# A two-layer graph network on one core: the order of GpSimd and ScalarE in the dense stage, and what the first gathers wait for

## The chip, the cores and the metric

The kernel runs on one core of one Trainium2 chip. A core has five engines with queues of their own: PE (TensorE, matmuls), ACT (ScalarE), DVE (VectorE), POOL (GpSimd) and SP (SyncE, which here only issues transfers). Each engine takes its instructions strictly in the written order, and engines meet at semaphores: an instruction may wait until a counter has reached a value. The metric is the time of one execution in microseconds on the device, as the median of several.

## The reference, cut to what matters

There are 6250 nodes with 128 features and 100000 edges with 128 features. All of it is float32.

```python
agg = segment_sum(edge_attr, dst)                       # stage 1: edge sums
h = relu(layernorm(x))                                  # stage 2: dense
h = relu(concat([h, agg]) @ W1 + b1)
h = relu(h @ W2 + b2)
h = h @ W3 + b3
x1 = x + layernorm(h) * ln_w + ln_b
xl = relu(layernorm(x1))                                # the attention's own stream
for l in range(2):                                      # stages 3 and 4
    xn = layernorm(xl); q, k, v = projections of (xn, pos, degree)
    a = segment_softmax(q[dst] . k[src] / 4)            # 8 heads of 16
    xl = xl + segment_sum(a * v[src]) @ Wo + bo
    xl = xl + gelu(layernorm(xl) @ W1 + b1) @ W2 + b2
out = x1 + xl
```

## The kernel before

The program has four stages, one after the other: the edge sums, the dense stage, and two attention layers, the first of which also makes the queries, keys and values (K|V) of the second.

**The dense stage** goes over the nodes in 13 units of four tiles of 128 nodes (the last has one tile). A unit needs four steps of a pipeline, so in one step each engine works on up to four units, called `a`, `c`, `d` and `e` from the newest to the oldest. A unit has four buffers' worth of names, by its number modulo four: `xb` (input rows), `z`, `xo`, `xob`, `hid` and so on, all cut from one big SBUF tensor, `arena`. In the profile all of them read `arena`, so a step is told by its line. The way of one unit through the stage is:

- `h1`, `h2`, `o` on PE (L1445 twice, L1450): the three layers of the perceptron, each but the last followed by a ReLU on ACT (`h1_sb`, `h2_sb`, L1500) that takes it from PSUM;
- DVE adds the bias (L1590) and takes mean and variance (`stats`, L1561 to L1570). POOL raises the variance to the power -0.5 (`rstd`, L1406) and makes the shift (L1408). ACT normalises the four tiles (`z1`, L1511). This trio occurs three times in a unit, with the numbers 1, 2 and 3. The powers are called `rstd1`, `rstd2`, `rstd3`;
- POOL multiplies by `ln_w` (the product, `zw`, L1431) and adds the input row (the addition, `x1`, L1417). Then come `stats2`, `rstd2`, `z2` (the ReLU'd stream) and `stats3`, `rstd3`, `z3`;
- PE transposes `z3` (L1440), ACT copies that (`xt_sb`, L1500), PE makes q, k and v tile by tile (L1462, L1463), DVE adds the degree's part (L1581), and SP stores q into SBUF (`queries`) and K|V into DRAM (`kv_rows`).

In a step POOL does, in this order: the addition of `d`, `rstd2` of `d`, a row added to the input of `c` (L1411), `rstd1` of `c`, `rstd3` of `d`, the product of `c`. ACT does: `h2_sb` of `c`, `xt_sb` of `e`, the first norm of `a`, `z2` of `d`, a copy, `z1` of `c`, `z3` of `d`, `h1_sb` of `a`, and it clears `agg`.

**The attention** goes over the edges in steps of 128, four steps to a quad. Per step POOL issues one indirect DMA (L2123), which gathers the K|V rows of 128 source nodes into one of 32 slots at the start of `arena`. Eight quads fill the slots, and then a quad's slots are free when DVE has weighed its values (L2270). PE spreads the queries to the edges (L2205) and sums the messages (L2214). After the dense stage every engine calls `dense_done`, which waits for all steps of all units on four engines and for all four kinds of transfer. After layer 0 POOL waits for `out`, which counts the stores of K|V and of q together.

Of the kernel before, what the change touches and what calls it, by code (L numbers as in the profile page):

```python
# [76 lines left out]

UNIT, BUFS = 4, 4
UNITS = -(-NT // UNIT)
UPS = FF // P  # L80
# [62 lines left out]
def gnn_kernel(nc, A, out):  # L143
# [7 lines left out]
    with ctx:  # L151
# [181 lines left out]
        area = Area(arena[:, :])  # L333
        z, t_sb, xo, xob, xb, hid = [], [], [], [], [], []
        for b in range(BUFS):
            z.append(area.take(4 * D).rearrange("p (t d) -> p t d", t=4))
            t_sb.append(area.take(4 * P))
            xo.append(area.take(4 * D).rearrange("p (t d) -> p t d", t=4))
            xob.append(area.take(4 * D).rearrange("p (t d) -> p t d", t=4))
            xb.append(area.take(4 * D).rearrange("p (t d) -> p t d", t=4))  # L340
            hid.append(area.take(FF // P * 4 * P))
        h1_t = [hid[b][:, 0:512] for b in range(BUFS)]
# [510 lines left out]
        def dve_between(dve, n):  # L853
            if n == 0:
                dve.wait_ge(s_degsum, 1)
                dve_degree_mean(dve)
            if n == 1:
                dve.wait_ge(s_degsum, 2)
                dve_degree_variance(dve)
            if n == 2:  # L860
                dve_degree(dve)


# [420 lines left out]

        TRANSFERS = {"loaded": 1, "saved": 1, "kept": 1, "out": 2}
        move_sem = {(name, b): sem(f"rows_{name}{b}") for name in TRANSFERS for b in range(BUFS)}
# [75 lines left out]


        def sp_between(sp, n):
            if n == 3:
                sp_attention_table(sp)

        def sp_dense(sp):
            def load(u):
                b, t = u.b, u.t  # L1370
                if u.again:
                    sp.wait_ge(*done("pool", "x1", u, 1))
                rows, p = u.rows(x)
                sp.dma_start(xb[b][0:p, 0:t, :], rows).then_inc(move_sem["loaded", b], 16)

            def project(u):

                sp.wait_ge(*done("dve", f"qkv{u.t - 1}", u))
                sp.sem_inc(Z.turn, 1)
                if not final_unit(u):  # L1380
                    sp.dma_start(u.nodes(q_all), qkv[u.b][:, 0:u.t, 0:D]).then_inc(move_sem["out", u.b], 16)
                sp.dma_start(u.rows(kv_dram[0])[0], qkv[u.b][:, 0:u.t, D:3 * D]).then_inc(move_sem["out", u.b], 16)

            def step(a, _, __, d, e):
                if a:
                    load(a)
                if d:
                    sp.wait_ge(*done("pool", "x1", d))
                    sp.dma_start(d.rows(x1_dram)[0], xo[d.b][:, 0:d.t, :]).then_inc(move_sem["saved", d.b], 16)
                    sp.wait_ge(*done("act", "z2", d))  # L1390
                    sp.dma_start(d.nodes(xcur), xob[d.b][:, 0:d.t, :]).then_inc(move_sem["kept", d.b], 16)
                if e:
                    project(e)
            return step
# [6 lines left out]
        def pool_dense(pool):  # L1401
# [96 lines left out]
        def act_dense(act):  # L1498
# [22 lines left out]
            def mlp_step(a, c, d, e):  # L1521
# [14 lines left out]
                if c:  # L1536
                    normalise(c, 1, xob, z)
                if d:
                    normalise(d, 3, xob, z)
                if a:  # L1540
                    act.wait_ge(*done("pe", "h1", a))
                    move(a, 0, h1_t[a.b], ACT.Relu, bias=cols_0[:, 0:1])
                    act.activation(a.nodes(agg), ones_f[:, 0:1].unsqueeze(1).to_broadcast([P, a.t, D]), ACT.Copy, scale=0.0
                                   ).then_inc(unit_sem("act", a), 1)
                if e and final_unit(e):
                    act.wait_ge(*done("dve", f"qkv{e.t - 1}", e))
                    act.dma_start(e.nodes(q_all), qkv[e.b][:, 0:e.t, 0:D]).then_inc(move_sem["out", e.b], 16)

# [89 lines left out]

        UPDATE_TRANSFERS = {"own": (1, 1), "x1": (0, 1), "kept": (1, 1), "out": (2, 0)}

# [77 lines left out]
        class Updates:  # L1718
# [37 lines left out]
            def rest(self):  # L1756
# [7 lines left out]
                self.eng.wait_ge(Z.added, (self.l + 1) * AT_STEPS)  # L1764
                for r in range(1, 2 * SPAN):
                    for gap in gaps:
# [17 lines left out]
        def sp_update(sp, l):  # L1784
            def stages(r, u):
# [17 lines left out]
                if r == SLOT["send"] and u.more:  # L1803

                    sp.wait_ge(*u.done("dve", f"qkv{u.t - 1}"))
                    sp.sem_inc(Z.turn, 1)
                    sp.dma_start(u.rows(kv_dram[l + 1]), u["qkv"][:, :, D:3 * D]).then_inc(update_move["out", u.b], 16)
                    if u.b != 2:
                        sp.dma_start(u.nodes(q_all), u["qkv"][:, :, 0:D]).then_inc(update_move["out", u.b], 16)
            return stages  # L1810
# [78 lines left out]
        def act_update(act, l):  # L1889
# [18 lines left out]
            def stages(r, u):  # L1908
# [24 lines left out]
                if u.more:  # L1933
# [5 lines left out]
                    if r == SLOT["send"] and u.b == 2:  # L1939
                        act.wait_ge(*u.done("dve", f"qkv{u.t - 1}"))  # L1940
                        act.dma_start(u.nodes(q_all), u["qkv"][:, :, 0:D]).then_inc(update_move["out", u.b], 16)
            return stages

        def dve_update(dve, l):
# [383 lines left out]
        def _(dve):  # L2328
# [4 lines left out]
            run_units(dve, dve_dense(dve), dve_between)  # L2333
            stage_first(dve)
            dve.wait_ge(s_nt_in, 16)
# [35 lines left out]
        def _(pool):  # L2371
# [6 lines left out]
            run_units(pool, pool_dense(pool), pool_between)  # L2378
            dense_done(pool)
            for l in range(LAYERS):  # L2380
                pool_attention(pool, l)
                if l + 1 < LAYERS:
                    for b in SETS:
                        pool.wait_ge(update_move["out", b], update_moves("out", b, l + 1))

# [36 lines left out]
```

## Time and profile before

| what | us |
|---|---|
| three timed runs | 3510.33, 3540.03, 3506.07 (median 3510.33) |
| the profiled execution, its own time | 3524.41 |
| its span, from the first to the last instruction | 3522.7 |

| stage | from to (us) | PE busy | ACT busy | DVE busy | POOL busy | PE clock |
|---|---|---|---|---|---|---|
| edge sums | 0 to 343 | 298.89 | 227.56 | 289.63 | 183.15 | 0.98 |
| dense | 343 to 516 | 132.55 | 112.82 | 92.40 | 92.05 | 0.89 |
| layer 0 | 516 to 2050 | 978.96 | 722.83 | 833.44 | 762.81 | 0.79 |
| layer 1 | 2050 to 3522.7 | 922.81 | 698.90 | 750.96 | 763.75 | 0.79 |

The clock is the mean share of full speed that was granted to TensorE: 1.0 is 2.4 GHz, 0.5 is 1.2 GHz. In a row of the timeline the first two numbers are the start and the duration in us, and a bracket at the end tells how long the engine sat idle before it and what ended that. "remote" and "another core or an unknown queue" mean that the profile knows of no engine of this core that ended a wait, and "issue" that it shows no wait at all.

### The profile page before, as it was taken

Reading aid. Unit: us, or ns where it says so; the run is one execution under the profiler, and the core shown is the slowest. Engines: PE = TensorE matmul, PEld = TensorE weight load, DVE = VectorE, ACT = ScalarE, POOL = GpSimd, SP = SyncE. Lnnn points to the kernel's source line nnn. Section 1 sums busy time; section 2 is a strip of 40 time slices with the busy share of each in tenths; the row PEclk is TensorE's granted clock in tenths of the full one; section 3 lists DMA queues with packets and bytes.
Section 4 is the critical chain, followed back from the end, with each engine's and each line's share of the span. In section 5 each row is a group of like instructions: output and inputs, shape, how many; then the busy total and the mean of one; then the engine's idle time right before and its main releaser. Section 6 shows DMA issues by size and latency. Waiting matters only on the chain.

```text
span 3522.7 us, 61210 instructions
## 1 busy us (share of the span) xinstructions
PE 2333.2 (66%) x13853; PEld 1998.0 (57%) x13854; DVE 1966.4 (56%) x7182; ACT 1762.1 (50%) x4914; POOL 1801.8 (51%) x1967
## 2 busy tenths in 40 slices
PE   7989774666666666666666745665666656666567
PEld 6988333555555555555555535565555555555556
DVE  7888543455555555555555624555555545555455
ACT  6766763344545454444444433454554545445454
POOL 5553555555555554544555245555555555555551
PEclk9999986777888888878788866787887888788888
DMA  7876332223232323222232122233222222222221
GB/s 211 247 213 189 105 120 83 81 80 89 83 89 84 88 83 86 83 86 84 84 89 85 49 85 79 78 86 86 83 83 84 85 83 84 81 86 84 84 84 37
DMA packets 200500, 339.85 MB, mean 96 GB/s; under 512 B 39750, under 2 KB 114307, under 8 KB 200208
## 3 DMA queue, kind: packets, MB, share of 16 engines
q0 software_dynamic: 80208, 216.22, 21.7%
q1 hardware_dynamic: 118976, 119.62, 11.0%
q14 instruction: 223, 1.83, 0.2%
q8 instruction: 69, 1.13, 0.1%
q10 hardware_dynamic: 1024, 1.06, 0.1%
HBM read 304.40 MB, written 20.71 MB: 92 GB/s over the span
## 4 chain that ended last, share of the span: by engine, by line
another core or an unknown queue 17%; issue 12%; PE 11%; DVE 8%; ACT 5%; DVEq 3%; ACTq 0%; DMA 0%; SPq 0%
PE bank L2214 4%; DVE aggregate L2262 2%; ACT arena L2144 2%; PE bank L1830 2%; PE bank L1836 2%; PE bank L2190 1%; DVE arena L2270 1%; PE bank L2205 1%; DVEq L2251 1%; DVE arena L2283 1%; DVE arena L2297 1%; DVEq L2262 1%; ACT L1911 1%; DVE arena L2312 1%
## 5 line engine op out<-in xcount | busy, mean ns | idle before, releaser
L2123 POOL DMA_INDIRECT arena<-kv_rows,idx_stage x1612 | 1526.6, 947 | 1424.3 <-DVE arena L2270 885.8
L2214 PE MATMUL bank<-arena 128*128 128x136 f32 x3328 | 701.8, 359 | 681.8 <-DVE aggregate L2262 573.9
L2214 PEld LDWEIGHTS bank<-arena 128*128 128x128 f32 x3328 | 589.1, 247 | 787.2 <-DVE aggregate L2262 459.8
L2262 DVE TENSOR_TENSOR aggregate<-bank,aggregate 128x136 f32 x1664 | 493.3, 296 | 873.2 <-remote 741.9
L2205 PE MATMUL bank<-queries,arena 128*128 x3328 | 541.2, 315 | 161.5 <-issue 56.6
L2205 PEld LDWEIGHTS bank<-queries,arena 128*128 128x128 f32 x3328 | 500.3, 229 | 190.1 <-issue 187.0
L2155 ACT ACTIVATE arena<-bank 128x512 f32<-128x512 f32 x416 | 246.1, 591 | 638.5 <-remote 438.4
L2144 ACT ACTIVATE arena<-iota_n,at_negdst 128x128 f32<-128x128 f32 x1664 | 527.1, 393 | 15.9 <-DMA kv_rows<-arena 15.9
L1891 ACT ACTIVATE arena<-bank 128x256 f32<-128x256 f32 (+1 forms) x225 | 84.6, 377 | 791.8 <-remote 533.7
L2283 DVE TENSOR_TENSOR arena<-bank,arena 128x512 f32<-128x512 f32 x416 | 284.6, 684 | 149.1 <-issue 74.8
L2190 PE MATMUL bank<-ident,arena 128*128 128x128 f32 x1664 | 325.5, 331 | 18.3 <-ACT arena L2149 15.9
L2270 DVE TENSOR_TENSOR arena<-arena,bank 128x512 f32<-128x512 f32 x416 | 282.6, 679 | 35.2 <-ACT arena L2171 30.1
L1836 PE MATMUL bank<-arena,w_up 128*128 128x256 f32 (+1 forms) x400 | 158.2, 541 | 194.5 <-ACT arena L1891 177.0
L2297 DVE TENSOR_REDUCE arena<-arena 128x32 f32<-128x512 f32 x416 | 281.7, 677 | 0.1
L2190 PEld LDWEIGHTS bank<-ident,arena 128*128 128x128 f32 x1664 | 264.3, 176 | 21.5 <-issue 15.9
L2149 ACT ACTIVATE arena<-arena 128x512 f32<-128x512 f32 x416 | 262.0, 630 | 14.7
L1125 PE MATMUL bank<-arena 128*128 128x128 f32 x1952 | 243.5, 284 | 24.0 <-DVE aggregate L1183 13.9
L1125 PEld LDWEIGHTS bank<-arena 128*128 128x128 f32 x1952 | 233.1, 198 | 27.8 <-issue 25.1
L1836 PEld LDWEIGHTS bank<-arena,w_up 128*128 128x128 f32 x400 | 101.3, 282 | 217.2 <-ACT arena L1891 185.3
L1080 POOL TENSOR_SCALAR arena<-iota_n,arena 128x128 f32<-128x128 f32 x120 | 104.8, 885 | 104.4 <-PE bank L1125 92.8
L1039 ACT ACTIVATE arena<-iota_n,arena 128x128 f32<-128x128 f32 x488 | 148.5, 386 | 10.2 <-DVE arena L589 10.2
L1047 ACT ACTIVATE arena<-arena 128x512 f32<-128x512 f32 x122 | 76.6, 631 | 87.2 <-PE bank L1125 86.3
(331 smaller groups left out, 2802.5 us busy)
## 6 DMA issues: line engine op xcount, KB each, us to landing
arena<-in_edge_attr_dram SPq DMA_DIRECT2D x244, 256.0 KB
arena<-kv_rows,idx_stage POOLq DMA_INDIRECT x1612
arena<-kv_rows SPq DMA_DIRECT2D x48, 256.0 KB
kv_rows<-arena SPq DMA_DIRECT2D x12, 512.0 KB, 3.9
kv_rows<-arena SPq DMA_DIRECT2D x24, 256.0 KB, 2.2
queries<-in_x_dram SPq DMA_DIRECT2D x13, 256.0 KB, 3.7
arena<-in_x_dram SPq DMA_DIRECT2D x12, 256.0 KB, 4.0
x_rows<-arena SPq DMA_DIRECT2D x12, 256.0 KB, 3.4
```

Source lines behind the costliest of these rows:

```text
L1125: last = pe.matmul(bank[:, 4 + s, 0:P], es_attr[:, h, s, j, :], es_sel[:, h, s, j, :], start=j == 0, stop=j == ES_SUB - 1)
L1836: pe.matmul(u.chunk(k), w_up[l][:, k * P:(k + 1) * P], u["t"], start=True, stop=True).then_inc(u.sem("pe"), 1)
L2123: pool.indirect_dma_start(kv[:, n, :], None, kv_dram[l], bass.IndirectOffsetOnAxis(idx_stage[:, half % 2, n:n + 1], 0)).then_inc(Z.kv_in[s ...
L2144: m = act.activation(dist[:, j, :], iota_n[:, :], ACT.Abs, bias=at_negdst[:, bass.ds(step + j, 1)])
L2149: act.activation(sel[:, r % SEL_SLOTS, :, :], dist, ACT.Relu, scale=-1.0, bias=1.0).then_inc(Z.sel, 1)
L2190: m = pe.transpose(bank[:, ATT_BANK[0][r % 2], j * P:(j + 1) * P], sel[:, r % SEL_SLOTS, j, :], ident[:, :])
L2205: m = pe.matmul(bank[:, ATT_BANK[1][r % 2], j * D:(j + 1) * D], sel_t[:, r % SELT_SLOTS, j, :], q_all[:, bass.ds(tiles[j], 1), :].rearrang ...
L2214: pe.matmul(sums_of(j), sel[:, r % SEL_SLOTS, j, :], msg[:, r % 2, j, :], start=True, stop=True).then_inc(Z.sum, 1)
L2262: dve.tensor_tensor(a, sums_of(j), a, ALU.add).then_inc(Z.added, 1)
L2270: dve.tensor_tensor(msg[:, r % 2, :, 0:D].rearrange("p j (h c) -> p j h c", h=HEADS), kv[:, s:s + QUAD, D:2 * D].rearrange("p j (h c) -> p ...
L2283: dve.tensor_tensor(prod[:, r % 2, :, :], bank[:, ATT_BANK[1][r % 2], :].rearrange("p (j d) -> p j d", j=QUAD), kv[:, s:s + QUAD, 0:D], AL ...
L2297: dve.tensor_reduce(a[:, 0, :], prod[:, r % 2, :, :].rearrange("p j (h c) -> p (j h) c", h=HEADS), AX_X, ALU.add).then_inc(Z.att, 1)
```

## The change

- **POOL in the dense stage**: the addition of a unit stands right behind its product, in the same step, and `rstd3` of the unit before stands behind both.
- **ACT in the dense stage**: `z3` stands at the end of a step, behind `h1_sb` and the clearing.
- **What the gathers wait for**: in front of layer 0 POOL calls `rows_stored` in place of `dense_done`: all K|V stores, and the other stores of the two buffers that the slots lie over. The buffers are laid out in `arena` in the order 1, 2, 3, 0, so that the slots cover those of units that end early. The indices of the first gathers are staged by DVE within the stage. In front of layer 1 POOL waits for the K|V stores alone.
- **SP**: stores K|V ahead of q, and at the end of layer 0 the q of the last pair of tiles goes a round later. DVE waits for two counters in place of one ahead of a projection.

```diff
+BUF_ORDER = (1, 2, 3, 0)
...
-        for b in range(BUFS):
...
+        for b in BUF_ORDER:
...
+        def rows_stored(eng):
+            for b in BUF_ORDER[0:-(-KV_SLOTS * 2 * D // UNIT_WORDS)]:
+                eng.wait_ge(move_sem["stored", b], 16 * TRANSFERS["stored"] * len(range(b, UNITS, BUFS)))
+            for b in BUF_ORDER:
+                eng.wait_ge(move_sem["rows", b], 16 * len(range(b, UNITS, BUFS)))
...
                 sp.sem_inc(Z.turn, 1)
+                sp.dma_start(u.rows(kv_dram[0])[0], qkv[u.b][:, 0:u.t, D:3 * D]).then_inc(move_sem["rows", u.b], 16)
                 if not final_unit(u):
-                    sp.dma_start(u.nodes(q_all), qkv[u.b][:, 0:u.t, 0:D]).then_inc(move_sem["out", u.b], 16)
-                sp.dma_start(u.rows(kv_dram[0])[0], qkv[u.b][:, 0:u.t, D:3 * D]).then_inc(move_sem["out", u.b], 16)
+                    sp.dma_start(u.nodes(q_all), qkv[u.b][:, 0:u.t, 0:D]).then_inc(move_sem["stored", u.b], 16)
...
             def mlp_step(a, c, d, e):
-                if d:
-                    pool.wait_ge(*done("pool", "zw", d))
-                    pool.tensor_tensor(xo[d.b][:, 0:d.t, :], z[d.b][:, 0:d.t, :], xb[d.b][:, 0:d.t, :], ALU.add
-                                       ).then_inc(unit_sem("pool", d), 1)
                 if d:
                     rstd(d, 2)
...
-                if d:
-                    rstd(d, 3)
                 if c:
                     pool.wait_ge(*done("act", "z1", c))
...
+                    pool.wait_ge(*done("pool", "zw", c))
+                    pool.tensor_tensor(xo[c.b][:, 0:c.t, :], z[c.b][:, 0:c.t, :], xb[c.b][:, 0:c.t, :], ALU.add
+                                       ).then_inc(unit_sem("pool", c), 1)
+                if d:
+                    rstd(d, 3)
...
-                if d:
-                    normalise(d, 3, xob, z)
                 if a:
                     act.wait_ge(*done("pe", "h1", a))
...
+                if d:
+                    normalise(d, 3, xob, z)
...
+                if r == SLOT["send"] + (u.b == 1) and u.more and u.b != 2:
+                    sp.dma_start(u.nodes(q_all), u["qkv"][:, :, 0:D]).then_inc(update_move["queries", u.b], 16)
...
-                    dve.wait_ge(*u.moved("out", 1))
-                    dve.sem_inc(Z.turn, 1)
+                    for name in ("rows", "queries"):
+                        dve.wait_ge(*u.moved(name, 1))
+                        dve.sem_inc(Z.turn, 1)
...
-            dense_done(pool)
+            rows_stored(pool)
```

POOL's queue in one step of the dense stage, with unit 2 as `c` and unit 1 as `d`, before. A power is a row with `minus_half`, the row under it its shift; a row of 128x512 is the row added to the input, the product or the addition, by its line.

```order
L1417 TENSOR_TENSOR arena<-arena 128x512 [waits pool_unit1]
L1406 TENSOR_TENSOR norm_stat<-norm_stat,minus_half 128x4 [waits dve_unit1]
L1408 TENSOR_TENSOR norm_stat<-norm_stat 128x4 [waits pool_unit1]
L1411 TENSOR_TENSOR arena<-arena 128x512 [waits act_unit2]
L1406 TENSOR_TENSOR norm_stat<-norm_stat,minus_half 128x4 [waits dve_unit2]
L1408 TENSOR_TENSOR norm_stat<-norm_stat 128x4 [waits pool_unit2]
L1406 TENSOR_TENSOR norm_stat<-norm_stat,minus_half 128x4 [waits dve_unit1]
L1408 TENSOR_TENSOR norm_stat<-norm_stat 128x4 [waits pool_unit1]
L1431 TENSOR_TENSOR arena<-arena 128x512 [waits act_unit2]
```

And the same step of the changed kernel, in its line numbers (L1413 and L1415 the power and its shift, L1418 the added row, L1432 the product, L1435 the addition).

```order
L1413 TENSOR_TENSOR norm_stat<-norm_stat,minus_half 128x4 [waits dve_unit1]
L1415 TENSOR_TENSOR norm_stat<-norm_stat 128x4 [waits pool_unit1]
L1418 TENSOR_TENSOR arena<-arena 128x512 [waits act_unit2]
L1413 TENSOR_TENSOR norm_stat<-norm_stat,minus_half 128x4 [waits dve_unit2]
L1415 TENSOR_TENSOR norm_stat<-norm_stat 128x4 [waits pool_unit2]
L1432 TENSOR_TENSOR arena<-arena 128x512 [waits act_unit2]
L1435 TENSOR_TENSOR arena<-arena 128x512 [waits pool_unit2]
L1413 TENSOR_TENSOR norm_stat<-norm_stat,minus_half 128x4 [waits dve_unit1]
L1415 TENSOR_TENSOR norm_stat<-norm_stat 128x4 [waits pool_unit1]
```

The last power of unit 1 (`rstd3`) has moved from ahead of the product of unit 2 to behind its addition. The addition has moved up from the next step.

ACT's queue from `z1` of unit 1 (the first row) over the end of that step to the first move of the next, before.

```order
L1511 ACTIVATE arena<-arena,norm_stat 128x128 [waits pool_unit1]
L1511 ACTIVATE arena<-arena,norm_stat 128x128 x3
L1511 ACTIVATE arena<-arena,norm_stat 128x128 [waits pool_unit0]
L1511 ACTIVATE arena<-arena,norm_stat 128x128 x3
L1500 ACTIVATE arena<-bank,arena 128x512 [waits pe_unit2]
L1543 ACTIVATE aggregate<-ones_f 128x4x128
L1500 ACTIVATE arena<-bank,arena 128x512 [waits pe_unit2]
```

And of the changed kernel, from the same row on.

```order
L1517 ACTIVATE arena<-arena,norm_stat 128x128 [waits pool_unit1]
L1517 ACTIVATE arena<-arena,norm_stat 128x128 x3
L1506 ACTIVATE arena<-bank,arena 128x512 [waits pe_unit2]
L1547 ACTIVATE aggregate<-ones_f 128x4x128
L1517 ACTIVATE arena<-arena,norm_stat 128x128 [waits pool_unit0]
L1517 ACTIVATE arena<-arena,norm_stat 128x128 x3
L1506 ACTIVATE arena<-bank,arena 128x512 [waits pe_unit2]
```

`z3` of unit 0, which waits for POOL, has moved from ahead of `h1_sb` of unit 2 to between the clearing and `h2_sb` of unit 2.

## Rows read from the trace of the kernel before

**Rows 1.** Page, part 4: shares of the chain that ended last.

```profile
another core or an unknown queue 17%; issue 12%; PE 11%; DVE 8%; ACT 5%; DVEq 3%; ACTq 0%; DMA 0%; SPq 0%
```

**Rows 2.** Stretches of the dense stage: each engine's busy us (count), PE clock, DMA.

```profile
432.00:444.00 12.00, 9.53 (x34) 4.34 (x34) 7.32 (x35) 9.33 (x23) 7.44 (x10) 1.00 0.44 134
492.00:496.00 4.00, 3.74 (x12) 2.23 (x12) 2.63 (x16) 1.62 (x4) 2.13 (x5) 0.60 0.51 169
```

**Rows 3.** Timeline of POOL in the dense stage.

```profile
396.21 1.27 POOL L1417 TENSOR_TENSOR arena<-arena 128x512 f32<-128x512 f32 x1
...
438.40 1.01 POOL L1406 TENSOR_TENSOR norm_stat<-norm_stat,minus_half 128x4 f32<-128x4 f32 x1 [1.03 <-DVE norm_stat L1570]
...
441.13 1.01 POOL L1406 TENSOR_TENSOR norm_stat<-norm_stat,minus_half 128x4 f32<-128x4 f32 x1 [1.44 <-DVE norm_stat L1570]
...
442.36 1.26 POOL L1431 TENSOR_TENSOR arena<-arena 128x512 f32<-128x512 f32 x1
443.70 1.26 POOL L1417 TENSOR_TENSOR arena<-arena 128x512 f32<-128x512 f32 x1
...
490.97 1.26 POOL L1417 TENSOR_TENSOR arena<-arena 128x512 f32<-128x512 f32 x1
```

**Rows 4.** Timeline of ACT in the same period.

```profile
439.73 1.65 ACT L1511 ACTIVATE arena<-arena,norm_stat 128x128 f32<-128x128 f32 x4 [0.60 <-POOL norm_stat L1408]
...
442.45 1.65 ACT L1511 ACTIVATE arena<-arena,norm_stat 128x128 f32<-128x128 f32 x4 [1.07 <-POOL norm_stat L1408]
...
444.00 0.67 ACT L1500 ACTIVATE arena<-bank,arena 128x512 f32<-128x512 f32 x1
...
445.88 0.69 ACT L1500 ACTIVATE arena<-bank,arena 128x512 f32<-128x512 f32 x1 [0.70 <-PE bank L1445]
```

**Rows 5.** Timeline of PE and DVE in the same period.

```profile
436.65 0.87 DVE L1561 BATCH_NORM_STATS2 bn<-arena 128x6 f32<-128x128 f32 x4
...
444.72 1.13 PE L1445 MATMUL bank<-arena 128*128 128x512 f32 x2 [1.53 <-ACT arena L1500]
...
446.62 1.16 PE L1450 MATMUL bank<-arena 128*128 128x128 f32 x8 [0.34 <-ACT arena L1500]
...
447.82 0.69 DVE L1590 TENSOR_TENSOR arena<-bank,arena 128x512 f32<-128x512 f32 x1 [1.15 <-PE bank L1450]
```

**Rows 6.** Timeline of PE at the end of the dense stage.

```profile
486.26 0.91 PE L1462 MATMUL bank<-w_qkv,arena 128*128 128x384 f32 x2 [0.73 <-DVE arena L1581]
...
491.66 0.71 PE L1445 MATMUL bank<-arena 128*128 128x128 f32 x2 [2.48 <-ACT arena L1500]
...
503.96 1.65 PE L1462 MATMUL bank<-w_qkv,arena 128*128 128x384 f32 x2 [0.69 <-ACT arena L1500]
```

**Rows 7.** Timeline of SP's queue, ACT and POOL where layer 0 begins.

```profile
513.49 2.51 SPq L1382 DMA_DIRECT2D kv_rows<-arena  x2
...
517.77 1.27 ACT L2144 ACTIVATE arena<-iota_n,at_negdst 128x128 f32<-128x128 f32 x4 [4.99 <-DMA kv_rows<-arena]
...
518.83 1.11 POOL L2123 DMA_INDIRECT arena<-kv_rows,idx_stage  x1 [8.45 <-issue]
```

**Rows 8.** Timelines of ACT and POOL at the end of the first 32 gathers.

```profile
568.65 0.60 ACT L2155 ACTIVATE arena<-bank 128x512 f32<-128x512 f32 x1 [36.73 <-remote]
...
572.84 0.94 POOL L2123 DMA_INDIRECT arena<-kv_rows,idx_stage  x1 [9.13 <-DVE arena L2270]
```

**Rows 9.** Timelines where layer 1 begins, and of ACT after the gathers.

```profile
2046.99 0.65 SPq L1809 DMA_DIRECT2D queries<-arena  x1
2047.75 0.59 SPq L1807 DMA_DIRECT2D kv_rows<-arena  x1
...
2050.60 0.94 POOL L2123 DMA_INDIRECT arena<-kv_rows,idx_stage  x1 [77.09 <-DMA kv_rows<-arena]
...
2101.19 0.60 ACT L2155 ACTIVATE arena<-bank 128x512 f32<-128x512 f32 x1 [33.93 <-remote]
```

**Rows 10.** DVE's register operations at L2241: ns least, median, most.

```profile
L2241 DVEq FUSED_REGOPS  x32: 17/66/75, 1037.8 to 3392.8; - x32
```

More of the change, by code:

```diff
@@ L333, in gnn_kernel @@
         area = Area(arena[:, :])
-        z, t_sb, xo, xob, xb, hid = [], [], [], [], [], []
-        for b in range(BUFS):
[L336 to L341, printed above, removed]
+        z, t_sb, xo, xob, xb, hid = ([None] * BUFS for _ in range(6))
+        for b in BUF_ORDER:
+            z[b], xo[b], xob[b], xb[b] = (area.take(4 * D).rearrange("p (t d) -> p t d", t=4) for _ in range(4))
+            t_sb[b] = area.take(4 * P)
+            hid[b] = area.take(FF // P * 4 * P)
         h1_t = [hid[b][:, 0:512] for b in range(BUFS)]
@@ L861, in dve_between @@
                 dve_degree(dve)
+            if n == 3:
+                stage_first(dve)
         def pe_steps(pe, T):
@@ L1282, in steps_of @@
             }[who]
-        TRANSFERS = {"loaded": 1, "saved": 1, "kept": 1, "out": 2}
+        TRANSFERS = {"loaded": 1, "stored": 3, "rows": 1}
         move_sem = {(name, b): sem(f"rows_{name}{b}") for name in TRANSFERS for b in range(BUFS)}
@@ L1388, in step @@
                     sp.wait_ge(*done("pool", "x1", d))
-                    sp.dma_start(d.rows(x1_dram)[0], xo[d.b][:, 0:d.t, :]).then_inc(move_sem["saved", d.b], 16)
+                    sp.dma_start(d.rows(x1_dram)[0], xo[d.b][:, 0:d.t, :]).then_inc(move_sem["stored", d.b], 16)
                     sp.wait_ge(*done("act", "z2", d))
-                    sp.dma_start(d.nodes(xcur), xob[d.b][:, 0:d.t, :]).then_inc(move_sem["kept", d.b], 16)
+                    sp.dma_start(d.nodes(xcur), xob[d.b][:, 0:d.t, :]).then_inc(move_sem["stored", d.b], 16)
                 if e:
@@ L1544, in mlp_step @@
                                    ).then_inc(unit_sem("act", a), 1)
+                if d:
+                    normalise(d, 3, xob, z)
                 if e and final_unit(e):
                     act.wait_ge(*done("dve", f"qkv{e.t - 1}", e))
-                    act.dma_start(e.nodes(q_all), qkv[e.b][:, 0:e.t, 0:D]).then_inc(move_sem["out", e.b], 16)
+                    act.dma_start(e.nodes(q_all), qkv[e.b][:, 0:e.t, 0:D]).then_inc(move_sem["stored", e.b], 16)
             return mlp_step
@@ L1637, in gnn_kernel @@
         assert sorted(BEHIND.values()) == list(range(SPAN + 1, 2 * SPAN))
-        UPDATE_TRANSFERS = {"own": (1, 1), "x1": (0, 1), "kept": (1, 1), "out": (2, 0)}
+        UPDATE_TRANSFERS = {"own": (1, 1), "x1": (0, 1), "kept": (1, 1), "rows": (1, 0), "queries": (1, 0)}
         UPDATE_UNITS, UPDATE_TILES, UPDATE_BANKS = (FULL - 1, 1, 1), (DUO, DUO, 1), ((6, 7), (0, 1), (2, 3))
@@ L1764, in rest @@
                 self.eng.wait_ge(Z.added, (self.l + 1) * AT_STEPS)
-                for r in range(1, 2 * SPAN):
+                for r in range(1, 2 * SPAN + 1):
                     for gap in gaps:
@@ L1806, in stages @@
                     sp.sem_inc(Z.turn, 1)
-                    sp.dma_start(u.rows(kv_dram[l + 1]), u["qkv"][:, :, D:3 * D]).then_inc(update_move["out", u.b], 16)
-                    if u.b != 2:
-                        sp.dma_start(u.nodes(q_all), u["qkv"][:, :, 0:D]).then_inc(update_move["out", u.b], 16)
+                    sp.dma_start(u.rows(kv_dram[l + 1]), u["qkv"][:, :, D:3 * D]).then_inc(update_move["rows", u.b], 16)
+                if r == SLOT["send"] + (u.b == 1) and u.more and u.b != 2:
+                    sp.dma_start(u.nodes(q_all), u["qkv"][:, :, 0:D]).then_inc(update_move["queries", u.b], 16)
             return stages
@@ L1940, in stages @@
                         act.wait_ge(*u.done("dve", f"qkv{u.t - 1}"))
-                        act.dma_start(u.nodes(q_all), u["qkv"][:, :, 0:D]).then_inc(update_move["out", u.b], 16)
+                        act.dma_start(u.nodes(q_all), u["qkv"][:, :, 0:D]).then_inc(update_move["queries", u.b], 16)
             return stages
@@ L2333, in _ @@
             run_units(dve, dve_dense(dve), dve_between)
-            stage_first(dve)
             dve.wait_ge(s_nt_in, 16)
@@ L2383, in _ @@
                     for b in SETS:
-                        pool.wait_ge(update_move["out", b], update_moves("out", b, l + 1))
+                        pool.wait_ge(update_move["rows", b], update_moves("rows", b, l + 1))
         @block.tensor
```

## The prediction

> **What bounds the kernel now.** I first asked what the end of the program hangs on. The chain of waits [rows 1] gives the largest share, 17%, to waits that no engine of this core ended, 12% to issue and 11% to PE; POOL is not in it, and ACT has 5%. The share says what the whole program waits for, and not what 173 us of dense stage wait for, so the rest is read from the two places that the change touches.
>
> The first is the steady part of the dense stage. PE is busy 9.53 us of 12 there at a granted clock of 1.00, and POOL 7.44 [rows 2]: no engine is full, so the stage runs at the pace of a loop of waits. Its period is (490.97 - 396.21) / 8 = 11.85 us, from the addition that stands eight units apart [rows 3]. The timelines show the loop. Statistics of `c` begin on DVE at 436.65 [rows 5] and the power `rstd1` follows at 438.40. DVE goes on to the third statistics of `d`, whose power `rstd3` follows at 441.13, released by DVE [rows 3]. ACT then starts `z3` at 442.45 after 1.07 us of idling for POOL, and behind it in its queue `h1_sb` at 444.00 [rows 4]. PE had idled 1.53 us for that and starts `h2` at 444.72; ACT takes `h2_sb` at 445.88; PE starts `o` at 446.62, DVE the bias add at 447.82 [rows 4, 5], and the next statistics begin 0.72 us later, 0.69 of it the add itself, at 448.54. That is 11.89 us, the period within 0.05. The product is off this loop: `z1` runs from 439.73 to 441.38, the product begins at 442.36, 0.98 us behind it, because `rstd3` stands in between [rows 3, 4].
>
> The second place is the start of each layer. ACT resumes at 568.65 after 36.73 us of waiting and POOL, out of free slots, at 572.84 [rows 8]; in layer 1 ACT does so at 2101.19 [rows 9]. From the first gather that is 568.65 - 518.83 = 49.8 us [rows 7, 8] and 2101.19 - 2050.60 = 50.6 us [rows 9]. Two starts that differ in everything else agree within a microsecond, so I read this as a fixed distance: what the first gather gains, the layer gains.
>
> **The change part by part: the dense stage.** No operation is added or removed on POOL and ACT; four engines with queues in order get other neighbours. I follow the new loop with the gaps of the old rows.
>
> Statistics to `rstd1`: 438.40 - 436.65 = 1.75. `rstd1` to `z1`: 439.73 - 438.40 = 1.33. `z1` to the product, now next on POOL: its 1.65 us and 0.05 for the hand-over, 1.70. Product to addition: 443.70 - 442.36 = 1.34. The addition lasts 1.27, and only then does `rstd3` begin; it is ready long since. `rstd3` to `z3`: 442.45 - 441.13 = 1.32 [rows 3 to 5]. On ACT `h1_sb` and the clearing are by then done, since they only needed `h1` of PE and `z1` out of the way. But now `h2_sb` of the next step stands behind `z3`: 444.00 - 442.45 = 1.55 later. `h2_sb` to `o`: 446.62 - 445.88 = 0.74. `o` to the bias add: 1.20. Add to statistics: 0.72 [rows 3 to 5]. Sum: 1.75 + 1.33 + 1.70 + 1.34 + 1.27 + 1.32 + 1.55 + 0.74 + 1.20 + 0.72 = 12.92 us, against 11.85. That is 1.07 us for each of about 11 full units that follow one another: **+11.8 us**.
>
> The reason in words: the old loop went through `rstd3` as soon as DVE had its statistics. The new one goes through `rstd1`, `z1`, product, addition and `rstd3` one behind another, and the release of `z3`, 442.45 before, comes at 436.65 + 8.71 = 445.36. Moving `z3` behind `h1_sb` takes it off PE's wait for `h2`, but puts it ahead of `h2_sb`, on the same loop. The addition and the second statistics come earlier in the unit's life; they have a step to spare before, so I cost that gain at nothing. Its cover is that ACT's second norm and `z3`'s wait come later anyway. If I am wrong there, it is the first rival.
>
> SP's K|V store ahead of q in this stage: 0, as nobody reads either before the stage ends. The new places of the buffers: 0, no instruction changes its shape.
>
> PE's clock has no direct row for this. PE idles 1.53 us ahead of `h2` now and stays at 1.00 [rows 2, 5]; after 2.48 us of idling the stretch behind shows 0.60 [rows 2, 6]. In the new loop `h2` is over before `z3` begins, and the transposes wait for all of `z3`: about 2 us of idling, between the two. From below the cost is 0. From above it is the fallen stretch's price in every unit, 3.74 x (1 - 0.60) = 1.5 us, so 16 us. I take 0, since 2 us is about as near to the idling that cost nothing, and PE has 12.92 - 9.53 = 3.4 us to catch up in; the 16 stays in the range.
>
> **The gathers.** In layer 0 the last K|V store is issued to the queue at 513.49 and runs 2.51 us; ACT is let through at 517.77, with these rows as its releaser, POOL only at 518.83, 1.06 behind [rows 7]. Both wait for the same stage; POOL's is a long row of waits passed one by one. With the K|V stores and two buffers' other stores alone the row gets shorter, but the last K|V store is still the last to land, so no gather can come much ahead of ACT. The gain lies between 0 and 1.06 us; I take **-0.9**, since in the short row of layer 1 POOL comes at 2050.60 directly behind its K|V rows [rows 9]. The indices staged earlier by DVE are ready in time in both: 0.
>
> In layer 1 a q store of 0.65 us stands at 2046.99 and the last K|V store at 2047.75, 0.76 behind [rows 9]. The change sends that q a round later. Gain between 0 (if the store was late for DVE's sake) and 0.76; the stores follow directly, so I take **-0.75**.
>
> DVE waits for two counters where it waited for one in layer 0's projections: 24 units, each one more wait and one more count, at 0.066 us for a register operation [rows 10], at most 24 x 2 x 0.066 = 3.2 us, and 0 where DVE idles. I take **+1**.
>
> **Sum:** 11.8 + 1 - 0.9 - 0.75 = +11.2 us. The rows are those of an execution of 3524.41 us, which becomes 3535.6; it lies 14.1 above the median of 3510.33, and at the median's level the forecast is **3521.5**.
>
> **The rivals.** *The early product pays.* If the loop I read is not the one that binds and POOL's order is, a unit gains the 0.98 us that the product waited [rows 3, 4]: 11 x 0.98 = 10.8, with the gathers and DVE -11.4, 3499. For it: the addition leaves the next step's head, so `rstd2` comes sooner. Against it: the old loop adds up to 11.89 without the product.
>
> *PE loses its clock for good* (the other side). A pair of L1462 takes 0.91 us at the high level and 1.65 at the low one [rows 6]. If the idling of about 2 us ahead of the transposes drops TensorE to 1.2 GHz and it does not come back, PE's 9.53 us become 9.53 x 1.65 / 0.91 = 17.3 a unit, more than the 12.92, and PE becomes the bound: 17.3 - 11.85 = 5.4, times 11 is 60, less 0.6: 3570. It decides from the point where a unit's PE work is stretched beyond 12.92 us, and works in the dense stage alone. For it: the drop to 0.60 behind a gap of 2.48. Against it: 1.00 with gaps of 1.53 in every unit [rows 2, 5].
> The Trainium skill ("TensorE: Matmul & The Clock Gate", section "A second HAM failure mode: psum-queue depth-cycling") tells of a kernel in which TensorE's small idle times between groups of matmuls made the clock swing between its levels; by that rule the present gaps would already cost clock. The row of the steady stretch, at 1.00, does not bear it out so far, so this rival gets a small chance.
>
> *The start does not follow the gathers.* If ACT's 36.73 us ended by something that is not the gathers, the 1.65 us are not gained: 3523; if instead the first slots come so early that POOL's wait for free ones goes as well, 9.13 us [rows 8] are the most that a layer can get, twice, 3503. For it: the profile names no engine for the 36.73. Against it: the two distances of about 50 us.
> **How the numbers follow.** 1%, 35 us, is about what a measurement of this kernel tells from no change: the three runs shown span 34 us. Forecast 0.62, with its own range of 3508 to 3542 (the gathers and DVE at their ends and the clock's 16 above; below, a loop that is no longer than the old one). Early product 0.15. PE at the low level 0.11. The start otherwise 0.08. Something unforeseen 0.04, half of it a faster attention. The range goes from 3498, which takes in the early product, to 3548, which takes in the clock's partial cost and leaves out the lasting one. Faster by over 1% means under 3475: none of the cases but the unforeseen and the tail of the early product, 0.05. Slower by over 1% means over 3545: the lasting low level and a little of the forecast's upper end, 0.13. The same: 0.82.
>
> **What would show it.** The addition should follow its product directly, at a period near 12.9 us in place of 11.85. ACT should idle some 2.7 us for POOL ahead of `z3`, and `h2_sb` should start right behind `z3` with no wait for PE. PE's longest gap should stand ahead of the transposes, near 2 us, at a clock of 1.00; a mean of 0.6 to 0.8 there is the second rival. POOL's first gather should come within 0.3 us of ACT's first row in layer 0, and ACT's resumption about 50 us behind the gather in both layers. A period of 11.85 or less proves the loop wrong; a dense stage that is longer as forecast with a shorter total would mean that the layers gained more than their starts.

## The result and the profile after

The changed kernel takes 3532.77 us, the kernel before 3510.35 us, as medians of 42 runs each. The medians lie 22.4 us apart. The ratio is 1.0057, with a 95% interval of 1.0044 to 1.0070: by it the changed kernel is 20 us slower, between 15.5 and 24.6. The forecast was 11.2 us slower. The sign and the place were right, and the size was some 9 us short; the stated range held the result because it left room for a partial cost of the clock, which the sum had put at nothing.

The profiled execution of the changed kernel took 3525.93 us, which is only 1.5 more than that of before. Single executions differ by as much as the change, so the comparison goes by stages. The first gather issues at 541.67 in place of 518.83 [rows 7], 22.84 us later. From the first gather of layer 0 to the last instruction it is 3524.2 - 541.67 = 2982.5 us, where before it was 3522.7 - 518.83 = 3003.9. These 21 us are those of the two single executions: the one of before lay 14.1 us above its median, the one of the changed kernel 6.8 below. Four kernels of this study that do the same work between the first and the last gather of layer 0 take from 1440.7 to 1457.0 us for it on one chip.

POOL's additions in the changed kernel (the line is now L1435), and its first gather:

```profile
399.28 1.26 POOL L1435 TENSOR_TENSOR arena<-arena 128x512 f32<-128x512 f32 x1
...
510.52 1.26 POOL L1435 TENSOR_TENSOR arena<-arena 128x512 f32<-128x512 f32 x1
...
541.67 1.11 POOL L2130 DMA_INDIRECT arena<-kv_rows,idx_stage  x1 [8.09 <-issue]
```

The first two answer to 396.21 and 490.97 of [rows 3], eight units apart: 111.24 us in place of 94.76, a period of 13.91 in place of 11.85. So the 22.84 us are 3.07 ahead of the first of them, 16.48 in these eight units and 3.29 behind the second (31.15 in place of 27.86): the drain, the end of the stage in which no new unit comes in. Of the 3.07, 1.15 lie ahead of the stage, whose first row on POOL starts at 346.80 in place of 345.65.

POOL in one step, with the product (L1432), the addition and then the power `rstd3`:

```profile
436.31 1.01 POOL L1413 TENSOR_TENSOR norm_stat<-norm_stat,minus_half 128x4 f32<-128x4 f32 x1 [3.85 <-DVE norm_stat L1576]
437.41 0.20 POOL L1415 TENSOR_TENSOR norm_stat<-norm_stat 128x4 f32<-128x4 f32 x1
439.37 1.27 POOL L1432 TENSOR_TENSOR arena<-arena 128x512 f32<-128x512 f32 x1 [1.76 <-ACT arena L1517]
440.72 1.26 POOL L1435 TENSOR_TENSOR arena<-arena 128x512 f32<-128x512 f32 x1
441.94 1.01 POOL L1413 TENSOR_TENSOR norm_stat<-norm_stat,minus_half 128x4 f32<-128x4 f32 x1
```

The product now waits for `z1` and for nothing else, and `rstd3` follows the addition with no bracket: it was ready before. The addition stands 1.35 us behind the start of its product, but so it did before, at 1.34 (442.36 and 443.70 in [rows 3]): the last operation of a step and the first of the next are neighbours in POOL's queue. What changes its place in that queue is `rstd3` alone. ACT in the same step, `h1_sb`, `z3` and `h2_sb`:

```profile
441.13 0.69 ACT L1506 ACTIVATE arena<-bank,arena 128x512 f32<-128x512 f32 x1 [1.84 <-PE bank L1451]
...
443.26 1.65 ACT L1517 ACTIVATE arena<-arena,norm_stat 128x128 f32<-128x128 f32 x4 [0.93 <-POOL norm_stat L1415]
444.81 0.67 ACT L1506 ACTIVATE arena<-bank,arena 128x512 f32<-128x512 f32 x1
```

`h2_sb` stands directly behind `z3`, with no wait for PE, as foretold. And PE, with `h2`, the transposes of `z3` (L1446) and `o` (L1456):

```profile
441.87 1.13 PE L1451 MATMUL bank<-arena 128*128 128x512 f32 x2 [0.78 <-ACT arena L1506]
444.96 1.07 PE L1446 MATMUL bank<-ident,arena 128*128 128x128 f32 x4 [1.97 <-ACT arena L1517]
445.83 1.91 PE L1456 MATMUL bank<-arena 128*128 128x128 f32 x8
```

Here is what the forecast lacked. PE idles 1.97 us ahead of the transposes, and what stands behind is slower: `o` takes 1.91 us where it took 1.16 [rows 5]. The windows of that step and of the two microseconds behind the gap say why (columns as in [rows 2]):

```profile
432.00:446.00 14.00, 11.25 (x36) 5.62 (x36) 7.32 (x35) 9.33 (x21) 7.53 (x10) 0.87 0.38 116
446.00:448.00 2.00, 2.00 (x10) 1.87 (x9) 0.22 (x1) 1.93 (x5) 0.27 (x1) 0.50 0.00 0
```

The granted clock is 0.50 there, TensorE's lower level, in place of a steady 1.00 [rows 2]. From 390 to 488 every `o`, eight of them, takes between 1.91 and 2.08 us, and every second group of transposes, later in the same unit, is back at 0.66: the clock falls in each unit behind that gap and comes back within the unit.

### The profile page after: what moved, and what is told of

Same layout as the page of the kernel before. It is cut to its first block and busy times, and to the rows that moved or that the text cites. A ratio compares the mean times of both kernels' runs of the same rounds, so it can differ in the third digit from the quotient of the medians.

```text
span 3524.2 us, 61195 instructions
## 1 busy us (share of the span) xinstructions
PE 2360.9 (67%) x13853; PEld 2015.0 (57%) x13854; DVE 1972.3 (56%) x7182; ACT 1762.6 (50%) x4914; POOL 1803.2 (51%) x1967
## 3 DMA queue, kind: packets, MB, share of 16 engines
q8 instruction: 69, 1.13, 0.1%
## 5 line engine op out<-in xcount | busy, mean ns | idle before, releaser
L2221 PEld LDWEIGHTS bank<-arena 128*128 128x128 f32 x3328 | 593.7, 249 | 732.1 <-DVE aggregate L2269 423.8
L2162 ACT ACTIVATE arena<-bank 128x512 f32<-128x512 f32 x416 | 246.0, 591 | 619.7 <-remote 418.2
L2151 ACT ACTIVATE arena<-iota_n,at_negdst 128x128 f32<-128x128 f32 x1664 | 527.0, 393 | 16.1 <-DMA queries<-arena 16.0
L1842 PE MATMUL bank<-arena,w_up 128*128 128x256 f32 (+1 forms) x400 | 148.0, 512 | 172.1 <-ACT arena L1897 160.7
L1125 PEld LDWEIGHTS bank<-arena 128*128 128x128 f32 x1952 | 237.0, 201 | 25.8 <-issue 25.2
```

The lines of the kernel that those rows point to most:

```text
L1125: last = pe.matmul(bank[:, 4 + s, 0:P], es_attr[:, h, s, j, :], es_sel[:, h, s, j, :], start=j == 0, stop=j == ES_SUB - 1)
L1842: pe.matmul(u.chunk(k), w_up[l][:, k * P:(k + 1) * P], u["t"], start=True, stop=True).then_inc(u.sem("pe"), 1)
L2151: m = act.activation(dist[:, j, :], iota_n[:, :], ACT.Abs, bias=at_negdst[:, bass.ds(step + j, 1)])
L2221: pe.matmul(sums_of(j), sel[:, r % SEL_SLOTS, j, :], msg[:, r % 2, j, :], start=True, stop=True).then_inc(Z.sum, 1)
```

## The experiments

Eight kernels ran, in two groups of four. Each group has its own chip and its own runs of the kernel before (median 3512.47 us in the first, 3564.74 in the second), so ratios are compared and times are not. The first group is the gathers' part alone, the matmul in PE's gap, the third power ahead, and `z3` back ahead of `h1_sb`.

The theory after the result: the order makes the loop longer by the 1.07 us that were worked out, and the idle time that it makes on PE costs as much again through the clock. The rivals: the order alone makes the whole period, or a part of the loss comes from the new waits or the layers.

### The gathers' part alone

```diff
                 if d:
+                    pool.wait_ge(*done("pool", "zw", d))
+                    pool.tensor_tensor(xo[d.b][:, 0:d.t, :], z[d.b][:, 0:d.t, :], xb[d.b][:, 0:d.t, :], ALU.add
+                                       ).then_inc(unit_sem("pool", d), 1)
+                if d:
                     rstd(d, 2)
...
+                if d:
+                    rstd(d, 3)
                 if c:
                     pool.wait_ge(*done("act", "z1", c))
...
+                if d:
+                    normalise(d, 3, xob, z)
                 if a:
                     act.wait_ge(*done("pe", "h1", a))
```

(with the same lines taken out of their new places.)

> The changed kernel with POOL's and ACT's order of the dense stage as it was before; what the gathers wait for, the buffers' places and SP's order stay changed. Theory (all the loss is in the dense stage's order): a period of 11.85 us between additions, the clock of the steady stretch at 1.00, about 1 us under the kernel before, so a ratio of 0.9997 (0.37 us from layer 0's start and 0.68 from layer 1's, as read from the changed kernel's trace). Rival (part of the 20 us comes from the new waits or from the layers): 5 to 20 us over the kernel before, ratio 1.001 to 1.006, at a period of 11.85.

Measured: ratio 1.0003, with a 95% interval of 0.9977 to 1.0029 (as all intervals here). The additions are (489.28 - 394.38) / 8 = 11.86 us apart, and the steady stretch from 385 to 485 shows a clock of 1.00:

```profile
394.38 1.26 POOL L1424 TENSOR_TENSOR arena<-arena 128x512 f32<-128x512 f32 x1
...
489.28 1.26 POOL L1424 TENSOR_TENSOR arena<-arena 128x512 f32<-128x512 f32 x1
```

So the loss goes when the order goes. The upper end of the interval, 10 us, still leaves room for a small loss in the new waits, and the lower end for a gain of 8.

### The order alone

```diff
-                if d:
-                    pool.wait_ge(*done("pool", "zw", d))
-                    pool.tensor_tensor(xo[d.b][:, 0:d.t, :], z[d.b][:, 0:d.t, :], xb[d.b][:, 0:d.t, :], ALU.add
-                                       ).then_inc(unit_sem("pool", d), 1)
...
+                    pool.wait_ge(*done("pool", "zw", c))
+                    pool.tensor_tensor(xo[c.b][:, 0:c.t, :], z[c.b][:, 0:c.t, :], xb[c.b][:, 0:c.t, :], ALU.add
+                                       ).then_inc(unit_sem("pool", c), 1)
+                if d:
+                    rstd(d, 3)
```

(on the kernel before, with `z3` moved on ACT too.)

> The kernel before with POOL's and ACT's new order of the dense stage alone; gathers, buffers and SP as before. Theory (the whole loss is the order, the rest of the change is worth a microsecond or two): period 13.99, the first gather some 23 us after that of the kernel before, ratio 1.0065. Rival (order and new waits act together): ratio 1.003 or less.

Measured: ratio 1.0057, interval 1.0038 to 1.0076, the same as of the whole change, and somewhat under the 1.0065 expected. The period between 396.82 and 508.15 is 111.33 / 8 = 13.92 us.

```profile
396.82 1.26 POOL L1428 TENSOR_TENSOR arena<-arena 128x512 f32<-128x512 f32 x1
...
508.15 1.26 POOL L1428 TENSOR_TENSOR arena<-arena 128x512 f32<-128x512 f32 x1
```

### A matmul in PE's gap

```diff
                     product(c, 1, w2_0[:, :], h1_t[c.b][:, 0:c.cols]).then_inc(unit_sem("pe", c), 1)
+                    for _ in range(1):
+                        product(c, 0, w2_0[:, :], h1_t[c.b][:, 0:c.cols])
```

> The changed kernel with one more matmul of 128x512 on PE directly behind h2, into a bank that o overwrites (its result is never read). It takes about 1 of the 2 us that PE idles ahead of the transposes. Theory (the order costs 1.07 us a unit and PE's clock another 1.07, as it falls behind that idling): the transposes take 0.60 us instead of 1.07 and o 1.16 instead of 1.91, the period falls from 13.99 to 12.9, the stretch's clock rises from 0.86 to 1.00, and the kernel gets some 11 us faster than the changed one: ratio to the kernel before 1.003. Rival (the longer transposes and o have another cause, or the order alone makes the period 13.99): period 13.9 or more, ratio 1.006 or more.

Measured: ratio 1.0035, interval 1.0014 to 1.0057, or 12 us in place of 20. The intervals of the two ratios overlap, so the timing alone does not show that the added work makes the kernel faster than the changed one; the trace does. PE's rows show `h2` and the added matmul in one group, then the transposes and `o`; POOL's show the additions and the first gather:

```profile
435.99 1.98 PE L1451 MATMUL bank<-arena 128*128 128x512 f32 x4 [0.78 <-ACT arena L1508]
439.08 0.66 PE L1446 MATMUL bank<-ident,arena 128*128 128x128 f32 x4 [1.11 <-ACT arena L1519]
439.66 1.16 PE L1456 MATMUL bank<-arena 128*128 128x128 f32 x8
```

```profile
396.19 1.26 POOL L1435 TENSOR_TENSOR arena<-arena 128x512 f32<-128x512 f32 x1
...
499.27 1.26 POOL L1435 TENSOR_TENSOR arena<-arena 128x512 f32<-128x512 f32 x1
...
531.04 1.11 POOL L2132 DMA_INDIRECT arena<-kv_rows,idx_stage  x1 [8.09 <-issue]
```

The gap is 1.11 us, `o` is back at 1.16, and the stretch from 385 to 497 has a clock of 1.00 where the changed kernel has 0.86. The period is (499.27 - 396.19) / 8 = 12.885 us. The loop had been worked out as 12.92. With the clock held, the order is seen alone: 8 x (12.885 - 11.845) = 8.3 us of the 16.48 in those eight units, and the other 8.2 are the clock's. The first gather issues 541.67 - 531.04 = 10.6 us earlier than in the changed kernel; 1.7 of that lie ahead of the stage, and 8.9 within it. The drain, 531.04 - 499.27 = 31.77, stays as long as the changed kernel's 31.15. The matmul does not hold the clock there: it is 0.50 from 505 to 533.

### The third power ahead of the product

```diff
+                if d:
+                    rstd(d, 3)
                 if c:
                     pool.wait_ge(*done("act", "z1", c))
...
-                if d:
-                    rstd(d, 3)
```

> The changed kernel with the third power put back ahead of the product; the addition stays directly behind the product and z3 stays at ACT's end of the step. Theory (only the third power's place behind product and addition lengthens the loop): the period is 11.9, the clock about 1.00, and the ratio to the kernel before 1.000 (0.9997 with the 1 us of the starts). Rival (z3's new place on ACT, ahead of h2_sb, costs by itself): period 12.4 or more, ratio 1.002 or more.

Measured: ratio 0.9995, interval 0.9970 to 1.0019; six units from 406.70 to 477.56 take 70.86, a period of 11.81, at a clock of 1.00 from 396 to 477. Over eight units, from 394.93 to 490.39, it is 11.93, as the last of them takes 12.83. One power and its shift in another place, 1.2 us of POOL's time, decide the loss, as far as the timing resolves it. `z3` behind `h1_sb` costs nothing that can be measured here, and the addition has the same neighbours in POOL's queue as before.

```profile
406.70 1.26 POOL L1437 TENSOR_TENSOR arena<-arena 128x512 f32<-128x512 f32 x1
...
477.56 1.27 POOL L1437 TENSOR_TENSOR arena<-arena 128x512 f32<-128x512 f32 x1
```

### z3 back ahead of h1_sb

```diff
+                if d:
+                    normalise(d, 3, xob, z)
                 if a:
                     act.wait_ge(*done("pe", "h1", a))
...
-                if d:
-                    normalise(d, 3, xob, z)
```

> The changed kernel with z3 put back ahead of h1_sb on ACT; POOL's new order stays. Theory (the loop then goes through z1, product, addition, third power, z3, h1_sb, h2, h2_sb, o in one row, with no step beside another): the old loop of 11.85 lengthened by the release of z3, 445.36 - 442.45 = 2.9 us: a period of 14.8 at full clock and up to 16 with PE's clock falling in the longer gap ahead of h2, 33 to 46 us over the kernel before, ratio 1.009 to 1.013. Rival (POOL's order costs nothing by itself, ACT's does): period 11.9, ratio 1.000.

Measured: ratio 1.0133, interval 1.0095 to 1.0170. The period is (500.29 - 402.02) / 6 = 16.38, at a clock of 0.83 from 402 to 500; the most that was expected was 16. ACT's part of the change thus repairs more than half of what POOL's part costs. PE now idles ahead of `h2`:

```profile
402.02 1.26 POOL L1435 TENSOR_TENSOR arena<-arena 128x512 f32<-128x512 f32 x1
...
500.29 1.26 POOL L1435 TENSOR_TENSOR arena<-arena 128x512 f32<-128x512 f32 x1
```

```profile
440.14 2.07 PE L1451 MATMUL bank<-arena 128*128 128x512 f32 x2 [4.52 <-ACT arena L1506]
```

### The same with PE kept busy ahead of h2

```diff
+                    for _ in range(4):
+                        product(c, 1, w1_0[:, 0, :], t_ahead if first_unit(c) else t_sb[c.b][:, 0:c.cols])
                     pe.wait_ge(*done("act", "h1_sb", c))
                     product(c, 1, w2_0[:, :], h1_t[c.b][:, 0:c.cols]).then_inc(unit_sem("pe", c), 1)
```

> The kernel with POOL's new order and z3 ahead of h1_sb, with four more matmuls of 128x512 on PE ahead of h2, where it idles 4.5 us a unit; their result is overwritten by h2. Theory (of that kernel's period of 16.4 the order makes 14.8 and the clock 1.6): period 14.8, clock near 1.00, some 17 us less than without them, ratio 1.008. Rival (the period is the order's alone): 16.4, ratio 1.013.

Measured: ratio 1.0080, interval 1.0051 to 1.0109. The period is (517.54 - 399.01) / 8 = 14.82, `h2` takes 1.13 in place of 2.07, and the clock from 385 to 497 is 1.00.

```profile
399.01 1.26 POOL L1435 TENSOR_TENSOR arena<-arena 128x512 f32<-128x512 f32 x1
...
517.54 1.26 POOL L1435 TENSOR_TENSOR arena<-arena 128x512 f32<-128x512 f32 x1
```

```profile
443.66 3.60 PE L1451 MATMUL bank<-arena 128*128 128x512 f32 x8
448.29 1.13 PE L1451 MATMUL bank<-arena 128*128 128x512 f32 x2 [1.03 <-ACT arena L1508]
```

A second loop, with the gap in another place, splits in the same way: of the 16.38 against 11.85, the order makes 2.97 us a unit and the clock 1.56.

### The first gather held back

```diff
             rows_stored(pool)
+            for k in range(3):
+                pool.tensor_tensor(unread[:, k, :], ones_f[:, 0:UNIT], half_neg[:, :], ALU.pow)
```

> The kernel with the gathers' part of the change alone, and three powers of 128x4 (1.09 us each) on POOL ahead of layer 0's first gather, whose result is not read. Theory (layer 0's start hangs on the gathers at a fixed distance): ACT resumes 50.5 us behind the first gather, so 53.5 + 3.3 = 56.8 us behind DVE's last add of the dense stage. Rival (it hangs on ACT or on something that the gathers don't set): still 53.5 us behind that add.

Measured in a single execution, which gives no ratio: the powers run from 515.72 on and the first gather issues at 518.86, which is 518.86 - 513.75 = 5.11 us behind DVE's last add, where the gathers' part alone has 518.03 - 515.13 = 2.90. So the gather is 2.2 us late, less than the 3.3 planned. ACT resumes 568.17 - 513.75 = 54.4 us behind that add, against 568.59 - 515.13 = 53.5.

```profile
513.14 0.61 DVE L1589 SCALAR_TENSOR_TENSOR arena<-wdeg_bc,degree,bank 128x384 f32<-128x384 f32 x1 [2.23 <-PE bank L1471]
...
518.86 1.11 POOL L2132 DMA_INDIRECT arena<-kv_rows,idx_stage  x1 [0.17 <-issue]
...
568.17 0.60 ACT L2164 ACTIVATE arena<-bank 128x512 f32<-128x512 f32 x1 [38.07 <-remote]
```

```profile
514.52 0.61 DVE L1588 SCALAR_TENSOR_TENSOR arena<-wdeg_bc,degree,bank 128x384 f32<-128x384 f32 x1 [2.23 <-PE bank L1470]
...
518.03 1.11 POOL L2131 DMA_INDIRECT arena<-kv_rows,idx_stage  x1 [8.08 <-issue]
...
568.59 0.60 ACT L2163 ACTIVATE arena<-bank 128x512 f32<-128x512 f32 x1 [37.07 <-remote]
```

Neither theory holds. Of 2.2 us that the gather loses ACT loses 1.0; the distance between them shrinks from 50.6 to 49.3. The gathers' part alone ran on the other chip, but the chip does not explain this: in the two kernels of the same chip with the same waits and no powers ahead, the one with PE kept busy ahead of `h2` and the one with PE kept busy in the drain, ACT resumes 53.6 us behind the add and 50.7 behind the gather. What sets ACT's resumption besides the first gather stays open.

### PE kept busy in the drain

```diff
+                if e and not c and e.t == UNIT:
+                    pe.wait_ge(*done("dve", f"qkv{UNIT - 1}", Unit(UNITS - 4)))
+                    for _ in range(3):
+                        pe.matmul(bank[:, 2 * ((UNITS - 4) % BUFS), 0:3 * D], ident[:, :], w_qkv[0][:, :], start=True, stop=True)
```

(on the kernel with the third power ahead of the product.)

> The changed kernel with the third power put back ahead of the product (as in the run of that name), and with three matmuls of 128x384 into an idle bank ahead of the last full unit's transposes, where PE idles 3.1 us in the kernel before and makes the q, k and v behind it at the low clock. Theory (the idling is what lowers the clock): those four take 0.91 us in place of 1.65, the stage ends some 3 to 4 us earlier, ratio 0.9985 to 0.999, which the timing can hardly tell and the trace can. Rival (the clock stays low there for another reason): still 1.65, no gain.

Measured: ratio 0.9984, interval 0.9966 to 1.0003: no gain is shown. The q, k and v behind the added matmuls do run at 0.91 us, but the matmuls themselves ran at the low level, at a clock of 0.50 from 500.00 to 504.50, and took 4.21 us. The transposes start at 504.50; in the kernel without them they start at 501.23. In this run PE had been at the low level since 490.77, so the matmuls could start only at 500.50; the question whether they help when they start at the high level stays open.

```profile
500.50 4.21 PE L1486 MATMUL bank<-w_qkv,ident 128*128 128x384 f32 x6
504.50 0.64 PE L1446 MATMUL bank<-ident,arena 128*128 128x128 f32 x4
505.83 0.91 PE L1468 MATMUL bank<-w_qkv,arena 128*128 128x384 f32 x2 [0.69 <-ACT arena L1510]
```

None of these kernels is shown to beat the kernel before.

## Why the prediction came out as it did, step by step

- **The bound was read rightly.** The steady loop of the kernel before adds up to its period, and the loop worked out for the new order, 12.92 us, was measured as 12.885 once the clock was held. The rival of an early product is refuted: the product does start as soon as `z1` is done, and the period rose. One reading was wrong: the prediction had the addition and the second statistics come earlier in a unit's life, but in POOL's queue the addition stood right behind its product before as well, so its sign of the addition following directly told nothing. The loop did not rest on it.
- **The clock is the term of the sum that was mis-sized.** The prediction named the gap of about 2 us ahead of the transposes (1.97 measured), priced it from 0 to 16 us, and took 0, since that idling was "about as near" to the 1.53 that cost nothing and PE had 3.4 us to catch up in. It cost 8.2 us in eight units. The slack argument failed because what is slowed is on the loop itself: the transposes and `o` stand directly behind the gap. In the unit shown `o` takes 1.91 us for 1.16, which is 0.75 more. The transposes ahead of it in PE's queue take 1.07 for 0.60, and so `o` starts 1.02 us behind `h2_sb` in place of 0.74, which is 0.28 more. Together that is 1.03 us a unit, or 8.2 in eight. What PE idles elsewhere in the unit does not give it back. The price could have been had from the trace of before: there `o` takes 1.83 us at 351.54, where the granted clock was 0.59 (351.50 to 353.40), and the transposes 1.12 at 502.16.
  The Trainium skill ("TensorE: Matmul & The Clock Gate", section "A second HAM failure mode: psum-queue depth-cycling") tells of a kernel in which small idle times between groups of matmuls come often enough that the clock swings between its two levels. The steady stretch of before did not show this; the trace of the changed kernel agrees, with 0.50 behind the gap and rows of 0.91 us for the L1468 pairs, the high level's time, later in the same unit.
- **The lasting low level did not come.** Its rival wanted a period of 17.3 with PE as the bound; the clock came back in each unit, and the mean of the step is 0.87.
- **The drain was left out.** The sum counted 11 units of a longer loop, and nothing behind them. `z3` also comes later within a unit's life, and the stage ends with the last unit's. From the last full unit's addition to the first gather the changed kernel takes 31.15 us, the order alone 539.72 - 508.15 = 31.57 and the kernel with the added matmul 31.77. Before it is 27.86, for the gathers alone 518.03 - 489.28 = 28.75, and with the third power ahead 517.05 - 490.39 = 26.66. So the new order, by the third power's place, costs some 3 us there. How much of that is the clock's stays open, as no run with the new order held the clock in the drain.
- **ACT's wait for POOL ahead of `z3`** was foretold as 2.7 us and is 0.93. ACT spends the rest waiting 1.84 us for `h1` of PE, one instruction earlier. This changes nothing in the loop, since `z3` starts when POOL's power is done.
- **The gathers' term was too large.** In layer 0 the first gather comes 541.67 - 538.76 = 2.91 us behind DVE's last add in place of 3.28, a gain of 0.4 and not 0.9: POOL still stands 0.72 behind ACT, where 0.3 at most was expected. In layer 1 it comes 3.12 behind in place of 3.80, a gain of 0.7, against 0.75. And that such a gain is worth its full amount is not borne out: in layer 0 ACT resumes 50.56 us behind the gather in place of 49.82, and so 53.47 behind DVE's last add in place of 53.10: no gain is seen there. The run with the gather held back also shows that the distance isn't fixed. Whether these tenths reach the end of the kernel is below what the timing resolves.

  ```profile
  538.15 0.61 DVE L1587 SCALAR_TENSOR_TENSOR arena<-wdeg_bc,degree,bank 128x384 f32<-128x384 f32 x1 [2.23 <-PE bank L1469]
  ...
  540.95 1.28 ACT L2151 ACTIVATE arena<-iota_n,at_negdst 128x128 f32<-128x128 f32 x4 [4.97 <-DMA queries<-arena]
  ...
  592.23 0.60 ACT L2162 ACTIVATE arena<-bank 128x512 f32<-128x512 f32 x1 [37.06 <-remote]
  ```

- **DVE's second wait**, taken at 1 us, was not measured by itself. The gathers' part alone bounds it, with the gathers, between a gain of 8 and a loss of 10 us.

Put together, by the trace: 8.3 us of order and 8.2 of clock in the eight units, 3.07 ahead of them (1.9 of it within the stage), 3.3 in the drain, 22.84 at the first gather, against 20 us in the timed runs with an interval up to 24.6. Two smaller errors of the forecast partly cancel by luck: it counted three units ahead of the eight at 1.07 each, 3.2 us, where 1.9 came, clock included, and it counted nothing for the drain, where 3.3 came.

## What to carry to other kernels

When a loop of waits sets the pace, write the loop down before and after the move, in each engine's queue order; here that gave the new period within 0.3% for a held clock, and 7% under the one that ran. Then look at where the new loop lets PE idle, and price the first matmuls behind that gap at both clock levels if they are on the loop: slack elsewhere on PE doesn't pay for them. And count the drain: an operation that comes later in a unit's life is paid for once more at the end of the stage.

## What the runs showed that was not expected

An added matmul whose result nobody reads, 0.85 us a unit on PE (1.98 for `h2` with it, 1.13 without), ended the dense stage some 9 us earlier, as the clock stayed at 1.00. With the gap cut from 1.97 to 1.11 us the clock no longer fell.

The clock in the drain differs between runs where the instructions ahead are the same. Behind the same gap of 1.29 us in step 13 the kernel with the third power ahead made its first q, k and v pair in 0.91 us at 492.17, and the one with matmuls added only later made it in 1.65 at 492.47. The two ran on different chips. So a single profile does not tell the clock of a short stretch.

```profile
490.83 0.66 PE L1446 MATMUL bank<-ident,arena 128*128 128x128 f32 x4 [1.29 <-ACT arena L1517]
...
492.17 0.91 PE L1468 MATMUL bank<-w_qkv,arena 128*128 128x384 f32 x2 [0.46 <-ACT arena L1506]
```

```profile
490.77 1.01 PE L1446 MATMUL bank<-ident,arena 128*128 128x128 f32 x4 [1.29 <-ACT arena L1521]
...
492.47 1.65 PE L1468 MATMUL bank<-w_qkv,arena 128*128 128x384 f32 x2 [0.26 <-ACT arena L1510]
```
